# Graph layer 1 of a four-layer GNN kernel: five one-hot packs ahead of the running sum, and the scaled Relu on ScalarE

**Trace summary.** How to read it: one execution, slowest core, us unless ns; L and a number is a source line. 1 busy time by engine, 2 the same in 40 slices (tenths; PEclk the granted TensorE clock), 3 DMA queues, 4 the chain that set the end, 5 groups by cost and what they waited for, 6 DMA issues and landing times.

```text
span 2877.2 us, 43225 instructions
## 1 busy us (share of the span) xinstructions
PE 1876.9 (65%) x15603; PEld 1374.0 (48%) x15603; DVE 2296.7 (80%) x4164; ACT 743.9 (26%) x1489; POOL 1259.4 (44%) x1073
## 2 busy tenths in 40 slices
PE   4753999998989733333333333333348599989995
PEld 2542555555456413233332332222324488889884
DVE  7888655142369879999999999999935999999997
ACT  3212444201047421111111111111114444444442
POOL 2002100330004037777777777777767000005996
PEclk8785999999999855555555555555569699999997
DMA  1001211233311025555555555555541000000001
GB/s 49 1 0 44 84 81 80 53 129 124 143 60 47 8 74 150 153 153 156 150 154 149 147 151 145 149 145 150 147 128 29 1 2 2 2 2 25 2 2 46
DMA packets 157136, 238.69 MB, mean 83 GB/s; under 512 B 68462, under 2 KB 85500, under 8 KB 154549
## 3 DMA queue, kind: packets, MB, share of 16 engines
q10 hardware_dynamic: 58176, 105.93, 11.5%
q0 software_dynamic: 32576, 59.60, 8.8%
q1 hardware_dynamic: 66229, 71.03, 7.4%
HBM read 152.80 MB, written 83.65 MB: 82 GB/s over the span
## 4 chain that ended last, share of the span: by engine, by line
PE 37%; POOL 30%; issue 13%; DVE 12%; DMA 6%; ACT 2%; POOLq 0%; SPq 0%; DVEq 0%; ACTq 0%
POOL shared L693 21%; POOL T L721 8%; PE bank L1018 7%; PE bank L891 7%; PE bank L1174 5%; PE bank L1167 5%; PE bank L894 3%; DVE sort_memory L1614 3%; DMA shared<-table,idx 3%; DVE sort_memory L1615 3%; PE bank L867 2%; DMA idx<-m_dram 2%; PE bank L1121 1%; PE bank L820 1%; PE bank L1148 1%
## 5 line engine op out<-in xcount | busy, mean ns | idle before, releaser
L693 POOL DMA_INDIRECT shared<-table,idx x808 | 813.7, 1007 | 380.1 <-issue 235.8
L974 PE MATMUL bank<-ident,shared 128*128 128x128 f32 x808 | 224.8, 434 | 675.5 <-DMA shared<-table,idx 675.5
L721 POOL DMA_INDIRECT T<-row_scan,last_row x50 | 261.8, 5237 | 652.6 <-DMA row_scan<-T 638.0
L974 PEld LDWEIGHTS bank<-ident,shared 128*128 128x128 f32 x808 | 144.3, 216 | 756.1 <-DMA shared<-table,idx 741.3
L1371 ACT ACTIVATE shared<-bank 128x512 f32<-128x512 f32 x202 | 120.7, 597 | 954.3 <-PE bank L982 947.1
L1174 PE MATMUL bank<-shared,R 128*128 128x216 f32 (+1 forms) x1500 | 343.8, 359 | 0.0
L1909 DVE TENSOR_TENSOR_SCAN shared<-shared,bank 128x512 f32<-128x512 f32 x202 | 258.5, 1280 | 84.9 <-PE bank L974 55.7
L2131 DVE TENSOR_TENSOR R<-R,doubled_memory 99x1368 bf16<-99x1368 bf16 x350 | 300.2, 858 | 0.0
L1167 PE MATMUL bank<-R 99*128 99x75 bf16 x6300 | 279.5, 200 | 25.4 <-issue 15.3
L1167 PEld LDWEIGHTS bank<-R 99*128 99x128 bf16 x6300 | 255.5, 99 | 75.3 <-issue 49.9
L1487 ACT ACTIVATE shared<-bank 128x450 f32<-128x450 f32 x350 | 196.0, 563 | 298.1 <-PE bank L1167 296.5
(11 more groups left out here) (376 smaller groups left out, 2994.9 us busy)
## 6 DMA issues: line engine op xcount, KB each, us to landing
shared<-restart_max ACTq DMA_DIRECT2D x202, 256.0 KB, 3.7
scan<-shared ACTq DMA_DIRECT2D x202, 256.0 KB, 3.3
shared<-count_dram SPq DMA_DIRECT2D x10, 2812.5 KB, 10.0
count_dram<-shared SPq DMA_DIRECT2D x7, 2812.5 KB, 10.0
shared<-table,idx POOLq DMA_INDIRECT x808, 3.3
idx<-m_dram SPq DMA_DIRECT2D x202, 2.0 KB
T<-keep_rows SPq DMA_DIRECT2D x2, 1575.0 KB, 6.6
row_scan<-T SPq DMA_DIRECT2D x12, 256.0 KB, 3.3
```

What stands on the lines that cost most here:

```text
L693: pool.indirect_dma_start(rows[:, s, j, :], None, table_dram, bass.IndirectOffsetOnAxis(ap=idx[s][:, j:j + 1], axis=0))\
L721: pool.indirect_dma_start(whole_rows[:, t, :], None, row_scan, bass.IndirectOffsetOnAxis(ap=last_row[:, t:t + 1], axis=0))\
L974: mm = pe.transpose(bank[s][:, j:512:4], rows[:, s, j, :], ident[:, :])
```

**Timings so far.**

| | before |
|---|---|
| median of 3 runs | 2881.03 us (2880.7 to 2883.14) |
| profiled execution | 2879.04 us, span 2877.2 us |
| VectorE busy | 2296.7 us (80%) |
| TensorE matmul busy | 1876.9 us (65%) |
| GpSimd busy | 1259.4 us (44%) |
| ScalarE busy | 743.9 us (26%) |

**Reference program.**

```python
def _L1_gnn_ref(x, edge_index, W, b, gamma, beta):
    ...
    h = x @ W.T + b
    deg = jax.ops.segment_sum(jnp.ones(row.shape, dtype=h.dtype), row, num_segments=N)
    dis = deg ** (-0.5)
    norm = dis[row] * dis[col]
    msg = norm[:, None] * h[row]
    agg = jax.ops.segment_sum(msg, col, num_segments=N)
    out = jax.nn.relu(agg)
    mu = jnp.mean(out, axis=-1, keepdims=True)
    var = jnp.var(out, axis=-1, keepdims=True)
    out = (out - mu) * jax.lax.rsqrt(var + LN_EPS) * gamma + beta
    return out + x
...
x = _layernorm(x + _L0_gnn_ref(...), axis=-1)
x = _layernorm(x + _L1_gnn_ref(...), axis=-1)
x = _layernorm(x + _L2_gnn_ref(...), axis=-1)
x = _layernorm(x + _L3_gnn_ref(...), axis=-1)
```

**Change tried.** VectorE makes the first five packs of the next group ahead of the running sum and the other 20 behind it; two groups of packs leave the loop, which then starts at 1. The multiplication by the degree and the Relu of layer 1 go from VectorE to ScalarE, as one activation a tile with a scale; VectorE takes the statistics of a group after it has added the next one.

```diff
+        rectified = sem("rectified")
...
             take_gcn(3, RG - 1, 1, T3)
+            for g in range(G):
+                act.wait_ge(v_taken, VJ["agg1", g] + 1)
+                for t in tiles(g):
+                    relu = act.activation(R3[:, t, :], R3[:, t, :], ACT.Relu, scale=nv[:, DIS, t:t + 1])
+                relu.then_inc(rectified, 1)
             root_of_variance()
             normalize_tiles(R3, R1)
...
-            def group_of_one_hots(i, packs, g, before, skip=0):
+            def group_of_one_hots(i, packs, g, before, skip=0, stop=RS):
 
                 dve.wait_ge(doubled_ready, g * 2 + 2)
-                for n in range(skip, RS):
+                for n in range(skip, stop):
                     if before is not None or n >= OH:
                         dve.wait_ge(built, g * RS + (n - OH + 1))
                     one_hots(i, packs, n, n % OH)
...
             group_of_one_hots(1, packs1, RG, 0, skip=OH)
+            group_of_one_hots(0, packs1, RG + 1, 0, stop=OH)
             dve.wait_ge(keep_all_loaded, 16)
             dve.wait_ge(z_taken, 3 * RG)
             dve.tensor_tensor_scan(T1[:, 0:RG * RC], keep_all[:, 0:RG * RC], T2[:, 0:RG * RC], 0.0, ALU.mult, ALU.add)\
                 .then_inc(rows_scanned, 1)
-            with dve.Fori(0, RG // 2) as h:
+            group_of_one_hots(0, packs1, RG + 1, 0, skip=OH)
+            group_of_one_hots(1, packs1, RG + 2, 0)
+            with dve.Fori(1, RG // 2) as h:
                 group_of_one_hots(0, packs1, h * 2 + (RG + 1), 0)
                 group_of_one_hots(1, packs1, h * 2 + (RG + 2), 0)
...
             for g in range(G):
                 take(("agg1", g), lambda b: dve.tensor_tensor(grows(R3, g), b, grows(whole_rows, g), ALU.add))
-                dve.wait_ge(v_taken, VJ["agg1", g] + 1)
-                for t in tiles(g):
-                    scaled = dve.tensor_scalar(R3[:, t, :], R3[:, t, :], nv[:, DIS, t:t + 1], 0.0, ALU.mult, ALU.max)
-                step(scaled)
-                stats_of(R3, g)
+                if g:
+                    dve.wait_ge(rectified, g)
+                    stats_of(R3, g - 1)
+            dve.wait_ge(rectified, G)
+            stats_of(R3, G - 1)
```

**Outcome.** Run time stayed within half a per cent, down by 0.35%.

With the change the kernel takes 2871.97 us (median of 10 runs, 2870.71 to 2878.54), before 2881.64 us (10 runs, 2877.55 to 2888.45): ratio 0.9965, 95% interval 0.9955 to 0.9975, which is 7 to 13 us less.

A forecast was written before the change was run, and what follows sets the result against it. VectorE was taken to hold TensorE up around the running sum and to be alone on the path in the normalization; 4.8 + 4.7 = 9.5 us off 2881.64 us gave 2871.5 us, range 2867.5 to 2875.5.

The forecast's parts named there:

- the first term: Around the running sum: five packs made ahead let TensorE begin at once, winning 4.8 us, between 3.9 and 5.8 us.
- the second: In the normalization: without the scaling on VectorE the last statistics end near 996.3 us instead of 1001.03, winning 4.7 us.
- Five steps are won, not the wait: Behind the scan TensorE takes up step 6 instead of step 1: 3.9 to 5.8 us won, not 8.42 us.
- How slow the steps behind the wait would be: Around the running sum: 5.8 us won with steps as they ran, 3.9 us if later ones are as slow; 4.8 taken.
- VectorE and ScalarE side by side at about 1.6 us a group of four tiles in the normalization: Normalization: VectorE needs about 1.65 us a group, ScalarE 1.56, the first Relu's wait about 1 us; 4.7 us won.
- Both gains reach the end: Everything behind the two places is a chain that starts earlier, so 4.8 + 4.7 = 9.5 us reach the end.
- The way to the other side: TensorE, without a lead, stays at about 1.5 us a step for 20 steps: 14 us lost, 2884.5 us; chance slower 0.03.

**Why the prediction was right, and which of its terms were mis-sized.**

The prediction was 2871.5 us from two gains, 4.8 us around the running sum and 4.7 us in the normalization; the kernel took 2871.97 us against 2881.64 us. The main cause of the 9.67 us won is that VectorE, which the rest waited for in both places, has less left to do there: five packs of one-hot matrices are made before the scan (the running sum) instead of behind it, and the scaling with the Relu is gone from its chain. The traces show 4.38 us less from the scan to the first take of layer 1's result (VectorE's addition that reads a group of it out of PSUM) and 5.51 us less from that take to the end of the statistics. With the packs ahead alone the kernel took 0.9983 of the time before (0.9973 to 0.9992) and showed the first gain only; with the Relu on ScalarE and the scan put back ahead of the packs it took 0.9972 (0.9962 to 0.9982) and showed the second only.

That the predicted 9.5 us came so near the measured time is luck in part: the first term was 0.4 us too large and the second 0.8 us too small.

**Five steps are won, not the wait: right.** A step is what TensorE does with one pack. TensorE had waited 8.42 us for the first pack behind a scan of 6.72 us. The prediction said that the scan would neither move nor shrink, and that only the five steps made ahead would be won, 3.9 to 5.8 us. In the trace the scan starts 0.69 us behind the last sum before and after, VectorE's idle time ahead of it went from 4.29 to 0.33 us, and TensorE still waits 3.97 us for the sixth pack. With the scan cut to half its columns (3.44 us) that wait fell to 0.69 us, so it is the scan that it waits for. Opening the loop had no part: with the loop opened and the old order the wait was 8.42 us again.

**How slow the steps behind the wait would be: mis-sized, 4.8 us against 4.38 us.** In the kernel before, the first three steps behind the wait were slow, 1.46, 1.50 and 1.26 us. The prediction left open how many of them would stay and took 4.8 us, the middle between a bound with all of them left (3.9 us) and one with none left (5.8 us); the 4.38 us lie nearer the first. Five steps at the full pace of 0.79 us are 3.9 us. Another 0.2 us came since TensorE took up the first pack behind the scan 0.90 us after VectorE had begun it (843.45 - 842.55), before 1.09 us (why is not shown), and 0.2 us since the five steps behind the wait took 5.56 us instead of 5.79 us. With half the scan no step was slow, which gave another 1.7 us.

**VectorE and ScalarE side by side at about 1.6 us a group of four tiles in the normalization: right in kind, too slow in size.** This is the term that was mis-sized most, 4.7 us against 5.51 us measured. The prediction gave VectorE 1.65 us a group and ScalarE 1.56 us, and put about 1 us on the wait for the first Relu. Measured, VectorE sets the pace with 1.50 us, ScalarE ends the four Relus of a group in 1.28 us and then waits, and the first wait is 0.75 us. As an estimate, the pace makes up about 0.6 us of the miss of 0.8 us (0.1 us a group over 6.25 groups), the first wait about 0.25 us.

ScalarE's 1.56 us came from another pass of ScalarE over the same 25 tiles, 9.73 us. That pass reads a scale and a bias from columns of memory, and one activation of it takes 480 ns; the new Relu reads only a scale and takes 386 ns. The trace has both forms (one line, its count, and nanoseconds shortest/median/longest):

```profile
L1348 ACT ACTIVATE R<-R,st x50: 477/480/492, 994.2 to 2238.7; 128x128 f32<-128x128 f32 x50
...
L1422 ACT ACTIVATE R<-R,nv x25: 384/386/403, 982.1 to 990.8; 128x128 f32<-128x128 f32 x25
```

The Trainium skill, in "ScalarE: Activation LUTs", section "What ACT_TABLE_LOAD costs", gives each operand read through a pointer about 93 ns, and an overlap of about 93 ns to activations that follow one another. The trace agrees: the two forms lie 480 - 386 = 94 ns apart, and four Relus end in 1280 ns, so each behind the first adds 298 ns, 88 ns less than 386. The two passes differ in their function too (Identity and Relu), and no run here changes one alone.

VectorE does take and statistics back to back in 1.50 us a group, before 2.54 us with the scaling. With two Relus of four left out the pace stayed at 1.50 us and only the waits at the start and the end (0.75 and 0.24 us) shrank, and with them the stretch, by 0.92 us. That VectorE needs 1.50 us and not 1.65 us fits the new order: before, each operation waited by semaphore for the end of the one before it on the same tiles (the scaling began 0.72 us behind the start of a take of 0.69 us); now the statistics belong to the group taken earlier and begin 0.61 us behind the start of the take. The new order without the move to ScalarE was not run.

**Both gains reach the end: right.** From the scan to the first gather of the next layer it is 10.26 us less, at the end 9.67 us in the medians, interval 7 to 13 us. So most of it arrives; a loss of up to 3 us behind that gather lies within the interval and is not excluded.

**The way to the other side, TensorE slow (about 1.5 us a step) for the 20 steps left, 14 us: did not happen.** Three steps were slow, 1.51, 1.50 and 0.94 us, from 844.27 to 848.22 us, and then they lay 0.79 us apart again. During them VectorE, which makes a pack in about 0.78 us, got ahead again.

**What to carry to other kernels.**

When a long operation blocks the producer of a ring of buffers, and the producer is idle before it (4.29 us here), filling the ring ahead of it wins the consumer's steps for the buffers that the ring holds, not the consumer's whole wait: of 8.42 us of waiting 3.97 us stayed. When work moves to an idle engine, take its cost from an instruction with the same operands: an activation with one column operand took 386 ns, one with two 480 ns. At the 9.73 us that 25 of the dearer form take, ScalarE would need 1.56 us a group, by this estimate more than VectorE's 1.50 us; with the cheaper one it waits for VectorE. Where one engine then waits for the other's result, let it work on the group before; here only the waits at the start and the end of the pipeline were paid for, 0.75 and 0.24 us.

**What the runs showed of the hardware.**

With the change TensorE's clock did not fall while TensorE waited, but behind the wait. These are windows of the trace after: the wait, then the steps behind it one by one (columns: window, its length, busy time and instructions of PE, PEld, DVE, ACT, POOL, then the granted clock, DMA share, GB/s):

```profile
839.50:843.40 3.90, 0.00 (x0) 0.00 (x0) 3.90 (x4) 0.00 (x0) 0.00 (x0) 1.00 0.00 0
843.40:844.20 0.80, 0.75 (x9) 0.43 (x9) 0.80 (x3) 0.33 (x1) 0.00 (x0) 1.00 0.00 0
844.20:845.70 1.50, 1.50 (x11) 0.89 (x10) 1.50 (x5) 0.77 (x2) 0.00 (x0) 0.50 0.05 11
845.70:847.20 1.50, 1.50 (x10) 0.83 (x9) 1.50 (x6) 0.55 (x1) 0.00 (x0) 0.50 0.00 0
847.20:848.20 1.00, 1.00 (x10) 0.66 (x9) 1.00 (x4) 0.35 (x1) 0.00 (x0) 0.79 0.00 0
848.20:849.00 0.80, 0.80 (x10) 0.50 (x9) 0.80 (x3) 0.56 (x2) 0.00 (x0) 1.00 0.00 0
```

The granted clock is 1.00 (2.4 GHz) through the whole wait of 3.97 us and the first step behind it, 0.50 (1.2 GHz) for about 3 us in which TensorE is fully busy, and 1.00 again. In the kernel before, with 8.42 us of waiting, it was 1.00 for the first 2 us of the wait, 0.63 on average in the wait, and 0.50 from the first step behind it on:

```profile
834.30:842.60 8.30, 0.00 (x0) 0.00 (x0) 7.65 (x4) 1.23 (x3) 0.00 (x0) 0.63 0.00 1
842.60:844.10 1.50, 1.42 (x9) 0.81 (x10) 1.50 (x5) 0.55 (x1) 0.00 (x0) 0.50 0.00 0
```

So a wait can be paid for by work that comes after it: about 1.7 us here, as the run with half the scan shows, where TensorE waited 0.69 us and the clock stayed at 1.00.

The running sum costs 6.72 us for 3150 columns and 3.44 us for 1575, (6.72 - 3.44) / 1575 = 2.08 ns a column. An addition of two tensors of nearly the same width on VectorE, in the kernel before, took 3.49 / 3200 = 1.09 ns a column:

```profile
968.87 3.49 DVE L2035 TENSOR_TENSOR T<-T,R 128x3200 f32<-128x3200 f32 x1
```

So a column of the scan is nearly twice as dear as one of a plain operation on two tensors.
